# A graph layer's gathers gated by a register, in four sets instead of three

**Profiler page.** One profiled execution on the slowest core, in us unless ns is written; L12 is line 12 of the kernel. 1 busy time (PEld: TensorE's weight loads), 2 busy tenths in 40 slices (PEclk: granted clock), 3 DMA queues, 4 the chain that ended last, 5 costly groups with the idle time before them and its releaser, 6 DMA issues.

```text
span 628.1 us, 11160 instructions
## 1 busy us (share of the span) xinstructions
PE 499.5 (80%) x3416; PEld 419.9 (67%) x3416; DVE 352.2 (56%) x1332; ACT 355.7 (57%) x876; POOL 390.3 (62%) x409
## 2 busy tenths in 40 slices
PE   7589999797767735887777676689999999787875
PEld 3468888376656525765555555469999999765665
DVE  8699737898675279987777662321212222323252
ACT  3745688999976300997777761603557764620202
POOL 4000000377777778777777777777777777777773
PEclk8889999879897977979999999759999999967576
DMA  8446689411211111111111211121111121111123
GB/s 246 162 176 261 251 363 370 184 52 52 55 52 55 52 52 45 48 50 52 53 54 52 56 50 51 43 55 52 55 51 55 51 55 52 56 51 55 50 82 106
DMA packets 25031, 59.12 MB, mean 94 GB/s; under 512 B 7734, under 2 KB 14496, under 8 KB 21776
## 3 DMA queue, kind: packets, MB, share of 16 engines
q0 software_dynamic: 12512, 25.65, 14.6%
q1 hardware_dynamic: 10794, 30.51, 12.6%
q10 hardware_dynamic: 1670, 2.26, 1.3%
HBM read 29.53 MB, written 28.86 MB: 93 GB/s over the span
## 4 chain that ended last, share of the span: by engine, by line
PE 37%; POOL 32%; issue 12%; DMA 11%; DVE 6%; ACT 1%; POOLq 0%; ACTq 0%
POOL gath L354 32%; PE ps L847 12%; PE ps L851 12%; DMA gath<-table,sidx 8%; PE ps L765 3%; PE ps L767 3%; PE ps L766 3%; PE ps L782 2%; DVE rank L534 1%; DMA bases_sb<-in_bases 1%; PE ps L726 1%; PE ps L856 1%; DVE rank L513 1%; DMA ytile<-weights 1%; DMA table<-ytile 1%
## 5 line engine op out<-in xcount | busy, mean ns | idle before, releaser
L354 POOL DMA_INDIRECT gath<-table,sidx x391 | 382.5, 978 | 229.1 <-DMA table<-ytile 110.2
L847 PE MATMUL ps<-gath,x_sb 128*128 128x128 f32 x1512 | 279.9, 326 | 89.2 <-DMA gath<-table,sidx 42.6
L847 PEld LDWEIGHTS ps<-gath,x_sb 128*128 128x128 f32 x1512 | 226.7, 222 | 135.4 <-issue 134.5
L645 DVE TENSOR_SCALAR x_sb<-iota_row,srow 128x256 f32<-128x256 f32 x378 | 135.1, 364 | 204.7 <-PE ps L847 199.9
L421 ACT ACTIVATE slotoh<-bases_sb,code_f 128x128 f16<-128x128 f16 x610 | 187.2, 388 | 73.8 <-DVE tileoh L602 72.1
L796 PE MATMUL ps<-tileoh,slotoh 128*128 128x163 f16 (+1 forms) x610 | 80.4, 241 | 4.7 <-ACT slotoh L421 4.7
L602 DVE TENSOR_SCALAR tileoh<-one_tile,tile_f 128x163 f16<-128x163 f16 (+1 forms) x305 | 83.8, 276 | 0.0
L430 ACT ACTIVATE ytile<-iota_node,snode 128x3200 f32<-128x3200 f32 x13 | 38.5, 2963 | 77.4 <-PE ps L851 61.4
L601 DVE TENSOR_SCALAR bases_sb<-one_slot,slot_f 128x128 f16<-128x128 f16 x305 | 78.7, 259 | 3.0 <-ACT slotoh L421 2.4
L414 ACT COPY ytile<-ps 128x512 f32<-128x512 f32 x100 | 58.3, 592 | 30.2 <-PE ps L767 23.7
L851 PE MATMUL ps<-gath,ytile 128*128 128x128 f32 x650 | 74.7, 275 | 0.0
(11 more groups left out here) (127 smaller groups left out, 243.4 us busy)
## 6 DMA issues: line engine op xcount, KB each, us to landing
table<-ytile SPq DMA_DIRECT2D x25, 1024.0 KB, 3.9
gath<-table,sidx POOLq DMA_INDIRECT x391, 2.5
out<-ytile SPq DMA_DIRECT2D x6, 256.0 KB
weights<-ytile SPq DMA_DIRECT2D x2, 512.0 KB, 3.7
ytile<-weights SPq DMA_DIRECT2D x2, 512.0 KB, 4.4
bases_sb<-in_bases ACTq DMA_DIRECT2D x1, 512.0 KB, 6.3
x_sb<-in_x ACTq DMA_DIRECT2D x1, 256.0 KB, 6.9
raw<-in_src SPq DMA_DIRECT2D x1, 75.0 KB, 8.2
```

Of the source, the lines that this page charges most:

```text
L354: nc.gpsimd.indirect_dma_start(out=gath[:, n % RG, :], out_offset=None, in_=table[:, :], in_offset=bass.IndirectOffsetOnAxis(ap=sidx[:, i, ...
L645: nc.vector.tensor_scalar(rowoh[:, m % RR, :], iota_row[:, :], srow[:, i, t:t + 1], None, ALU.is_equal).then_inc(rowoh_ready, 1)
L847: last = nc.tensor.matmul(acc[:, bass.ds(col + c * P, P)], rowoh[:, m % RR, c * P:(c + 1) * P], gath[:, n % RG, :], start=False, stop=Fals ...
```

**Timings so far.**

| | before |
|---|---|
| median of 3 runs | 630.75 us (630.4 to 633.29) |
| the profiled execution, its span | 629.9 us, 628.1 us |
| TensorE matmul busy | 499.5 us (80%) |
| GpSimd busy | 390.3 us (62%), 391 gathers of it 382.5 us |
| VectorE, ScalarE busy | 352.2 us, 355.7 us |
| share of the chain that ended last | PE 37%, POOL 32%, issue 12%, DMA 11%, DVE 6% |
| idle of GpSimd for the table's stores | 110.2 us, one wait |
| table store, issue to landing | 3.9 us median |
| gather, issue to landing | 2.5 us median |

**Task.**

```python
x = N(0, 1) (3125, 128) f32
src = randint(50000, 0, 3125)
dst = (3125 * uniform(50000) ** 2.0)        # then src, dst = src[argsort(dst)], dst[argsort(dst)]
edge_type = randint(50000, 0, 16)
...
out = x @ w_self.T
weights = einsum('rb,bio->rio', coefficients, bases)      # (16, 128, 128)
row, col = src, dst
msg[e] = x[col[e]] @ weights[edge_type[e]]
out = out.at[row].add(msg)
return layernorm(x + out)
```

**Patch.** The edges are sorted in four sets of 60, 100, 124 and 107 new tiles, of which the first two are placed in batches. Before the table is made, GpSimd fills its last six tiles of nodes with zeros (1,024 KB each), three of them once the weights are loaded. The first set's 48 gathers wait for the stores of tiles 0 to 18, and then for as many stores as the largest `dst` in the first 60 tiles needs, a number that VectorE computes and GpSimd reads into a register. The second set's first gather waits for all stores. The sort's steps for sets 2 and 3 have one-hots of the sums between them. The ring of gather buffers has 32 places instead of 36, and the 25 products of x with the self weights come at sum 200 instead of 232.

```diff
-NEW = (110, 130, 151)
...
+SET_AT = [next(n for n, o in enumerate(ORDER) if o[0] == i) for i in range(SETS)]
...
-RG = 36
+PARTIAL = 6
+EARLY = NB - PARTIAL
+RG = 32
 RR = 12
 GU = 4
 GP = 8
 PB = 12
 RP = 2 * PB
-BATCHES = -(-WIDTH[0] // PB)
-FIRST_SELF = 232
-AHEAD = (0, RP, 0)
-SPAN = (0, 82, 108)
-BEGIN = (0, 0, 100)
+BATCHED = 2
+BATCHES = [-(-WIDTH[i] // PB) for i in range(BATCHED)]
+FIRST_SELF = 200
+BEGIN = (None, None, 30, sum(NEW[:2]) + 8)
+SPAN = (None, None, sum(NEW[:2]) - CARRY - RR - 2 - 30, NEW[2] - CARRY - RR - 12)
 def placed(i, n):
-    if n < BEGIN[i]:
-        return 0
-    return min(TILES[i], AHEAD[i] + (TILES[i] - AHEAD[i]) * (n - BEGIN[i]) // SPAN[i])
+    return max(0, min(TILES[i], TILES[i] * (n - BEGIN[i]) // SPAN[i]))
...
+        prefix_at, left_at = {}, {}
...
             rows = table.rearrange("(n t) o -> n (t o)", t=TYPES)
             for q in range(NB):
                 sp.wait_ge(y_copied, YC * (q + 1))
+                if q == EARLY:
+                    sp.wait_ge(filled, 16 * PARTIAL)
                 sp.dma_start(rows[q * P:(q + 1) * P, :], ytile[:, q % RY, :]).then_inc(y_stored[q % RY], 16)
...
             iota(iota_row[:, :], [[1, BLOCK]], 0, late_consts)
+            nc.gpsimd.memset(gath[:, 0:TYPES, :], 0.0).then_inc(gath_zero, 1)
             iota(iota_node[:, :], [[1, NB * P]], 0, late_consts)
+            rows = table.rearrange("(n t) o -> n (t o)", t=TYPES)
+            pool.wait_ge(gath_zero, 1)
+            pool.wait_ge(bases_loaded, 16)
+            pool.wait_ge(x_loaded[1], 32)
+            for q in range(EARLY, NB):
+                if q == EARLY + PARTIAL // 2:
+                    pool.wait_ge(w_ready[0], 16)
+                    pool.wait_ge(w_ready[1], 16)
+                pool.dma_start(rows[q * P:(q + 1) * P, :], gath[:, 0:TYPES, :].rearrange("p t o -> p (t o)")).then_inc(filled, 16)
             def gather(n):
                 i, t, _ = ORDER[n]
@@ -356,11 +387,20 @@
                     in_offset=bass.IndirectOffsetOnAxis(ap=sidx[:, i, t:t + 1], axis=0)
                 ).then_inc(gathered[n % RG], 16)
+            pool.wait_ge(filled, 16 * PARTIAL)
             for s in range(RY):
-                pool.wait_ge(y_stored[s], stored(max(q for q in range(NB) if q % RY == s)))
+                pool.wait_ge(y_stored[s], stored(max(q for q in range(EARLY) if q % RY == s)))
+            pool.wait_ge(need_known, 1)
+            needs = [pool.value_load(stores_need[0:1, a:a + 1], min_val=16, max_val=stored(NB - 1 - a)) for a in range(2)]
+            for s in range(RY):
+                pool.wait_ge(y_stored[s], needs[s > 0])
+                nc.gpsimd.nop(nofuse=True)
             for n in range(GATHERS):
                 i = ORDER[n][0]
-                if n == 0 or ORDER[n - 1][0] != i:
+                if n == SET_AT[1]:
+                    for s in range(RY):
+                        pool.wait_ge(y_stored[s], stored(max(q for q in range(NB) if q % RY == s)))
+                if n in SET_AT:
                     pool.wait_ge(indices_ready, i + 1)
                     nc.gpsimd.nop(nofuse=True)
                 if n >= RG and n % GU == 0:
@@ -414,7 +454,7 @@
...
             turn = 0
-            for i in range(1, SETS):
+            for i in range(BATCHED, SETS):
...
-            def count_blocks(i):
+            def largest_node():
+                dve.wait_ge(rest_loaded[0], 32)
+                nc.vector.tensor_reduce(top[:, :], dst_i[:, 0:TILES[0]], AX_X, ALU.max).then_inc(top_ready, 1)
+            def stores_needed():
+                step(nc.vector.tensor_scalar(group_i[:, :], top_i[:, :], (RY * P).bit_length() - 1, None, ALU.arith_shift_right))
+                step(nc.vector.tensor_copy(group_f[:, :], group_i[:, :]))
+                step(nc.vector.tensor_scalar(group_last[:, :], group_f[:, :], float((NB - 2) // RY), None, ALU.min))
+                nc.vector.tensor_scalar(stores_need[:, 0:1], group_f[:, :], 16.0, 16.0, ALU.mult, ALU.add)
+                step(nc.vector.tensor_scalar(stores_need[:, 1:2], group_last[:, :], 16.0, 16.0, ALU.mult, ALU.add))
+                dve.sem_inc(need_known, 1)
...
+            def count_blocks(i, more=lambda: None):
...
+                    if k % 3 == 2:
+                        more()
                 last.then_inc(counts_ready, 1)
...
-            def count_down(i):
+            def count_down(i, more=lambda: None):
                 c = WIDTH[i]
                 dve.wait_ge(prefix_ready, i + 1)
+                if i == 0:
+                    step(nc.vector.tensor_reduce(top_i[:, :], ps_top, AX_X, ALU.max))
...
+                    if k % 2:
+                        more()
                 step(last)
                 step(nc.vector.tensor_tensor(r[:, 0:6, :], r[:, 0:6, :], r[:, 6:12, :], ALU.add))
+                more()
                 step(nc.vector.tensor_tensor(r[:, 0:3, :], r[:, 0:3, :], r[:, 3:6, :], ALU.add))
+                more()
                 step(nc.vector.tensor_tensor(r[:, 0:3:2, :], r[:, 0:3:2, :], r[:, 1:13:11, :], ALU.add))
+                more()
                 step(nc.vector.scalar_tensor_tensor(both_i[:, 0:c], r[:, 0, :], -1.0, r[:, 2, :], ALU.mult, ALU.subtract))
...
-            def batch(b):
-                lo, hi = b * PB, min((b + 1) * PB, WIDTH[0])
-                n, t = (hi - lo) // 2, TILES[0]
-                buf = b % 2
-                if b >= 2:
-                    dve.wait_ge(batch_used, b - 1)
+            made = [0]
...
                                         iota_tile[:, 0:t, :].unsqueeze(1).broadcast_to([P, n, t, 2]), ALU.is_equal)
-                if b:
-                    dve.wait_ge(batch_ready, b)
+                if made[0]:
+                    dve.wait_ge(batch_ready, made[0])
...
                                              iota_slot[:, :, :].unsqueeze(1).broadcast_to([P, n, P, 2]), ALU.is_equal))
                 nc.vector.tensor_tensor(slot_hi[:, buf, 0:n, :, :], in_slot[:, 0:n, :, :],
-                                        pairs(code_hi[:, :].bitcast(F16), lo, hi, P), ALU.mult)
+                                        pairs(code_hi[:, f:f + hi].bitcast(F16), lo, hi, P), ALU.mult)
...
             def read_words(i):
                 t = TILES[i]
-                if i == 0:
-                    dve.wait_ge(batch_used, BATCHES)
+                if i < BATCHED:
+                    dve.wait_ge(batch_used, sum(BATCHES[0:i + 1]))
                 else:
-                    dve.wait_ge(place_used, sum(TILES[1:i + 1]))
...
             dve.wait_ge(src_loaded[0], 16)
             blocks_of(0, WIDTH[0])
+            largest_node()
             count_blocks(0)
-            dve.wait_ge(rest_loaded[0], 32)
             encode(0, WIDTH[0])
             low_part(0)
+            count_down(0)
             for c in range(YC):
                 dve.wait_ge(w_high, c + 1)
                 bank = slice(c * BANK, (c + 1) * BANK)
                 nc.vector.tensor_tensor(W_low[:, bank], W[:, bank], W_high[:, bank], ALU.subtract).then_inc(w_low, 1)
-            count_down(0)
+            stores_needed()
+            positions(0)
             low_part(1)
-            positions(0)
-            low_part(2)
             dve.wait_ge(wmix_made, YC)
             dve.wait_ge(consts, 5)
-            for b in range(BATCHES):
-                batch(b)
-                if b % 2 and b // 2 + 3 < XG:
-                    low_part(b // 2 + 3)
+            for b in range(BATCHES[0]):
+                batch(0, b)
+                if b + 2 < XG:
+                    low_part(b + 2)
             dve.wait_ge(src_loaded[1], SRC_ALL)
             blocks_of(FRESH[1], COLUMNS)
             dve.wait_ge(rest_loaded[1], REST_ALL)
             encode(FRESH[1], COLUMNS)
             nc.vector.tensor_tensor(wself_x[:, :], wselfT[:, :], ident[:, :], ALU.add).then_inc(wself_ready, 1)
             read_words(0)
             count_blocks(1)
             count_down(1)
             positions(1)
@@ -681,25 +745,33 @@
             def sums(i, end):
                 nonlocal n
                 while n < end:
-                    for j in range(placed(i, n), placed(i, n + 1)):
-                        onehots(i, j)
+                    if i is not None:
+                        for j in range(placed(i, n), placed(i, n + 1)):
+                            onehots(i, j)
                     row_onehot(n)
                     n += 1
-            for j in range(placed(1, 0)):
-                onehots(1, j)
-            sums(1, SPAN[1])
+            def one_sum():
+                sums(None, n + 1)
+            sums(None, RR)
+            for b in range(BATCHES[1]):
+                batch(1, b)
             read_words(1)
-            count_blocks(2)
-            sums(2, SPAN[1] + 6)
-            count_down(2)
-            sums(2, SPAN[1] + 14)
-            positions(2)
-            assert n <= BEGIN[2]
-            sums(2, BEGIN[2] + SPAN[2])
-            read_words(2)
-            assert n < BEFORE_LAST
```

(135 more changed lines are left out.)

**Predicted.** The prediction took GpSimd's issuing of indirect gathers as the bound from 118.56 us on: 630.75 less 23.5 for the earlier first gather plus 1.25 for the shorter run behind the wide tiles gave 608.5 us, range 600 to 621.

**Effect.** Run time went down by 3.1%.

| | before | after |
|---|---|---|
| median | 631.08 us (4 runs, 630.4 to 633.29) | 611.18 us (4 runs, 609.76 to 614.44) |
| ratio | | 0.9686, 95% interval 0.9639 to 0.9733 |
| span of the profiled execution | 628.1 us | 608.4 us |
| first gather, last gather | 118.6, 619.0 us | 97.6, 598.9 us |
| from first to last gather | 500.4 us | 501.3 us |

The change is faster by 3.1%, 19.9 us. Of the page of the changed kernel, busy time and the chain that ended last by engine; then two rows of its view of the tile gath: the gathers' durations (ns, min/median/max) and first and last start, and GpSimd's one long wait (us, times). They answer to the earlier trace rows.

What follows compares the result with a forecast made beforehand.

Steps and rivals of the forecast that it cites:

- GpSimd's row of gathers sets the end, so only its start counts: GpSimd's 391 gathers, one every 1.28 us: the first gather's time moves the end, if no new stall enters.
- that tail: After the last gather: the shorter run behind the wide tiles, 28 gathers not 72, may cost 1 or 2 us.
- The six last stores drop out of the wait, and the register adds nothing to it: First 48 gathers' wait: stores 0 to 18 suffice, since the first 7,680 sorted destinations end near 74, in tile 0.
- First gather near 95 us: Start of GpSimd's gathers: store 18 lands near 90, plus 4 and 2 us; a gain of 23 to 24 us.
- the two terms put on top: Added to store 18's landing near 90: 4 us for TensorE's wait on counts, 2 us for the zeros.
- the 2 us for the zeros: Before the first gather: 6 MB of zeros on busy queues add 2 us.
- The 4 us for TensorE waiting on VectorE's counts at the twelfth table tile: Table stage, tile 11: TensorE asks for set 1's counts, which VectorE may not have; 4 us added.
- The accumulator is free near 126 us with 25 of 32 buffers full: Start of the sums: accumulator banks free after table tiles and set 1's batches, near 126; some 25 buffers full, just enough.
- the strongest way to the other side: Late set 1 batches hold tiles 19 to 24 and first sums; buffers fill, gathers stall; 637 us, chance of slower 0.06.

**Why the prediction was right, and where its terms were off.**

**The main cause.** The end of this kernel follows its first gather, and the changed kernel starts it 21.0 us earlier (97.6 instead of 118.6 us) at the same length of the row of 391 gathers (501.3 and 500.4 us). With nothing but the wait for all 25 stores put back, the first gather came at 119.6 us and the kernel took 625.6 us, 0.9928 of the kernel before, against 0.9686 for the change: the early start carries some 15 of the 20 us. It is not the full 22.0 us by which the first gather moved, since the row was 6.0 us shorter when it did not run beside VectorE's batches. The rest is a balance. With the full wait and without the zeros, that is with the sets, batches and interleaved steps alone, the kernel took 617.7 us, 12.3 less than before. By the profiled executions, 14.1 us apart, 4.2 of them stand at the first gather and 6.7 are two slow single gathers that the kernel before had and this one had not: each had started inside a series of short VectorE instructions of the sort and was held to its end. With the zeros in as well it took 7.9 us more, 5.2 of them at the first gather.

**GpSimd's row of gathers sets the end, so only its start counts.** The prediction said so, and it held: the 19.7 us of the span are the 20.1 us by which the last gather moved, less 0.4 us of a longer tail. It had put 1.25 us on that tail.

**The six last stores drop out of the wait, and the register adds nothing to it.** Right in what is waited for: the waits on the register's values took no time. What was left out is the time to read the register: the first gather started 3.5 us after the last store it needed had landed (94.1 to 97.6), in the kernel before 0.9 us after. With the full wait put back it was 2.5 us. Why the loads of the register took longer in the early place stays open.

**First gather near 95 us.** It was 97.6. The forecast had the nineteenth store issued at 85.5 us: the fourth at 37, then five tiles of 4.1 us with batches and ten of 2.8 without. It was issued at 90.2. The table ran 6.5 us late at its fourth store (43.5 us), the five tiles with batches took 18.1 us instead of 20.5, since a batch of a smaller set is cheaper (3.6 us a tile), and 0.7 us went to small products between tiles. The landing took 3.9 us and the reading of the register 3.5.

Of the two terms put on top, the 2 us for the zeros were too few. Without zeros and with the full wait, the nineteenth store was issued at 84.3 us instead of 90.2, 5.9 us earlier: three stores of zeros share the queues with the weights, whose reading back took 11.9 us instead of 4.8. With all six moved behind the weights the first gather came at 93.3 us. The 4 us for TensorE waiting on VectorE's counts at the twelfth table tile were nothing: the counts were ready at 68.3 us and TensorE took them up at 69.2. Nor did such a wait show where the table ran 6.3 us earlier (no zeros): from the first store to the last took 79.0 us there and 78.6 here.

**The accumulator is free near 126 us with 25 of 32 buffers full.** The first sum started at 126.6 us as forecast, with 19 gathers issued by then, because they began later and ran slower. Where the profile puts GpSimd's idle time in the row down to TensorE, it is 0.3 us, the same as between any two gathers, so no buffer was ever missing, and the strongest way to the other side, in which late batches fill the ring, did not come.

**Nothing was said of a slower row beside the sort's batches.** This is the term that the sum lacked: from the first gather to the seventeenth passed 26.2 us where 20.1 is the pace, some 6 us. It did not show in the total because the kernel before lost as much elsewhere: a gap between two gathers is 1.25 us when nothing disturbs, which makes 489.1 us for 390 gaps, so 11.4 us were lost before and 12.2 after. Before, the larger part was two single gathers of 3.75 and 4.82 us and ten neighbours at 1.22; after, the sixteen beside the batches and one single gather of 3.72. VectorE does it without any table store near: when 32 pairs of a batch's products were added on VectorE far behind the table, the kernel went to 624.9 us and gathers beside them to 1.70 us. With 64 such products one at a time, each waited for, it took 610.7 us, because most gathers then started just before a product's end; two that started earlier in a product took 1.25 and 1.49 us.

So the time, 611.2 us for 608.5, was near in part by luck: in the start of the row the zeros and the register were put too low and the counts and the batches too high, and the loss beside the batches was about as large as that of two slow gathers that the kernel before had met by its timing.

**What to carry to other kernels.**

Where one engine issues a long, even row of instructions up to the end, find what starts the row and read every part of a change for what it does to that one moment; then count the row's own gaps against their undisturbed pace, before and after. Filler traffic that looks free stands in the way of whatever small transfer is on the path at that time: here 3 MB of zeros made a 1 MB round trip of the weights 7 us longer, and moving them behind it gave the first gather 4.3 us back. If GpSimd issues gathers, look at what VectorE runs beside them: a gather that starts while a long VectorE instruction with two inputs in SBUF runs is held until its end, and a run of such instructions that is longer than the gap between two gathers always catches one.

**What the runs showed of the hardware.**

- An indirect gather of 128 rows takes GpSimd 0.94 us and 0.30 us of issue. When at its start VectorE had been running an element-wise instruction of two inputs in SBUF (up to 128 x 1,536 16-bit elements, 0.95 us) for 0.06 us or more and with more than 0.13 us of it left, it ended 0.81 to 0.85 us after that instruction, in all 149 such cases of five profiles, and took up to 1.70 us. When it had started first, it lost less than 0.1 us. The Trainium skill, "SBUF — State Buffer", section "Who interferes with whom", says that a VectorE instruction with two inputs in SBUF contends with a GpSimd instruction that reads SBUF. The trace agrees, for single instructions and pairs alike (0.94 us alone, 1.49 beside a single one and 1.70 in a pair); the gather reads its row numbers (`sidx`) from SBUF. The same section of the Trainium skill takes it, as an inference, that such an instruction leaves the writing of descriptors alone; whether it is a read or a write of the gather that waits, no run here tells.
- A short one-hot of VectorE with one input (128 x 256, 0.35 us) held gathers too: the ten neighbours at 1.22 us in the kernel before each started within 0.04 us of such a one-hot's start and ended 0.85 us after its end.
- Single gathers of 2.9 to 4.8 us stand in all profiles but that of the full wait without zeros: numbers 94 and 211 before, 28 or 29 in the changed kernel and with the instructions added behind, 14 with the wait put back, 148 with the zeros moved. They cost 2 to 4 us each. All eight started inside a series of a dozen or more short VectorE instructions that ran without a gap (a step of the sort, one-hots, or both in turn), and ended 0.81 to 0.83 us after the last of the series. In each profile dozens of other gathers started with over 1.5 us of a series without a gap left and were not held to its end; what decides between the two stays open.
- Reading two values into registers and waiting on them took GpSimd about 1.6 us more than constants, between the landing of a store and the first gather (2.5 us instead of 0.9), and 2.6 us more in the changed kernel (3.5 us).
